# A decoder of six layers on one core: the order of variance and negative mean, the transfers of the negative maxima, and the expert and gate weights

## The diff under test

In every norm the variance plus epsilon is made first and the negative mean second; both now count on `var_ready`, and GpSimd waits for the first before the root and for the second before the product. In the attentions the transfer of the high part waits for `nqh_ready` alone, ahead of the wait for `nq_ready`, which now stands before the low part's. In the mixing layer four transfers of one partition each become two of two partitions (48 and 112, and 49 and 113). The experts' input weights (128 columns) and gate weights (8 columns) lie in one operand of 136 columns, and one product replaces two.

```diff
--- before.py
+++ after.py
@@ -341,13 +341,15 @@
                 for t in range(TT):
                     own(nc.vector.bn_aggr(self.mv[:, t, :], self.stats[:, t, :]))
                 own.wait()
-                own(nc.vector.tensor_scalar(self.negative[:], self.mv[:, :, 0], -1.0, None, ALU.mult))
                 nc.vector.tensor_scalar_add(self.var[:], self.mv[:, :, 1], EPS).then_inc(self.var_ready, 1)
+                nc.vector.tensor_scalar(self.negative[:], self.mv[:, :, 0], -1.0, None, ALU.mult
+                                        ).then_inc(self.var_ready, 1)
 
             def pool_root(self, pool, own, n):
-                pool.wait_ge(self.var_ready, n + 1)
+                pool.wait_ge(self.var_ready, 2 * n + 1)
                 own(nc.gpsimd.tensor_tensor(self.rstd[:], self.var[:], minus_half[:], ALU.pow))
                 own.wait()
+                pool.wait_ge(self.var_ready, 2 * n + 2)
                 nc.gpsimd.tensor_tensor(self.shift[:], self.negative[:], self.rstd[:], ALU.mult
                                         ).then_inc(self.rstd_ready, 1)
 
@@ -750,9 +752,9 @@
                         sp.dma_start(self.stack[32 * slot:32 * slot + 32, :, 4 * j:4 * j + 4, :], self.qk[rows, parts]
                                      ).then_inc(self.stack_in, 16)
                 yield
-                sp.wait_ge(self.nq_ready, n + 1)
                 sp.wait_ge(self.rest_ready, self.rest)
-                for i, part in enumerate((self.nq.high, self.nq.low)):
+                for i, (part, ready) in enumerate(((self.nq.high, self.nqh_ready), (self.nq.low, self.nq_ready))):
+                    sp.wait_ge(ready, n + 1)
                     sp.dma_start(self.stack[96 + i:97 + i, 0, :, :], part[0:H1, :]).then_inc(self.max_in, 16)
 
         ctx_parts = nc.dram_tensor("ctx_parts", (B, 2, P, S), F16, kind="Internal").ap()
@@ -918,11 +920,9 @@
                         sp.dma_start(self.k[64 * i + r:64 * i + r + 16, :, :],
                                      ctx_parts[n, part].rearrange("(g d) k -> d g k", d=HD2)).then_inc(s["k_in"], 16)
                 yield
-                sp.wait_ge(s["nq_ready"], n + 1)
-                for i in range(2):
-                    for p, part in enumerate((self.nq.high, self.nq.low)):
-                        sp.dma_start(self.q[64 * i + 48 + p:64 * i + 49 + p, :, :], part[16 * i:16 * i + 16, :]
-                                     ).then_inc(s["max_in"], 16)
+                for p, (part, ready) in enumerate(((self.nq.high, "nqh_ready"), (self.nq.low, "nq_ready"))):
+                    sp.wait_ge(s[ready], n + 1)
+                    sp.dma_start(self.q[48 + p:128:64, :, :], part[:, :]).then_inc(s["max_in"], 16)
 
             def pe(self, pe, banks, n):
                 s, b4 = self.s, self.b
@@ -968,7 +968,7 @@
                     if v < H2 // 2:
                         yield
                         if v == 0:
-                            pe.wait_ge(s["max_in"], 64 * (n + 1))
+                            pe.wait_ge(s["max_in"], 32 * (n + 1))
                             pe.wait_ge(s["v_ready"], n + 1)
                         banks.take(b4[0], b4[1])
                         for k in range(TT):
@@ -1585,9 +1585,9 @@
         class Experts:
 
 
-            def __init__(self, st, b, x, f_w, f_a, f_g, f_b, first_choice):
+            def __init__(self, st, b, x, f_w, f_ag, f_b, first_choice):
                 self.b, self.x = b, x
-                self.f_w, self.f_a, self.f_g, self.f_b, self.first_choice = f_w, f_a, f_g, f_b, first_choice
+                self.f_w, self.f_ag, self.f_b, self.first_choice = f_w, f_ag, f_b, first_choice
                 self.xn = sb(st, "lora_XN", [P, TT, D])
                 self.xt = Split(sb(st, "lora_XH", [P, DC, S], F16), sb(st, "lora_XL", [P, DC, S], F16))
                 self.norm = RowNorm(st, "lora", self.xn)
@@ -1620,10 +1620,8 @@
                         if n == 0:
                             pe.wait_ge(*weights_f.ready())
                         banks.take(b)
-                    product(bank[b][:, at:at + ER], [(xt(k, t), self.f_a.view(lambda t_: t_[:, k, :]))
-                                                     for k in range(DC)])
-                    last = product(bank[b][:, at + ER:at + ER + E], [(xt(k, t), self.f_g.view(lambda t_: t_[:, k, :]))
-                                                                     for k in range(DC)])
+                    last = product(bank[b][:, at:at + ER + E], [(xt(k, t), self.f_ag.view(lambda t_: t_[:, k, :]))
+                                                                for k in range(DC)])
                 last.then_inc(s["ag_ps"], 1)
                 banks.read_by(b, s["hw_ready"], n + 1)
                 yield
@@ -1800,8 +1798,7 @@
             xq_w = split_weight(l1, "xq_w", [P, DC, D])
             xo_w = split_weight(l1, "xo_w", [P, DC, D])
             f_w = split_weight(l1, "f_w", [P, DC, D])
-            f_a = split_weight(l1, "f_a", [P, DC, ER])
-            f_g = split_weight(l1, "f_g", [P, DC, E])
+            f_ag = split_weight(l1, "f_ag", [P, DC, ER + E])
             f_b = split_weight(l1, "f_b", [P, D])
             CT = split_weight(l1, "CT", [P, S])
             cross_xn = sb(l1, "cross_XN", [P, TT, D])
@@ -1815,7 +1812,7 @@
             cross = Attention("cross", (4, 5, 6), row, xq_w, xkv_w.view(lambda t_: t_[:, 0:1, :]),
                               xkv_w.view(lambda t_: t_[:, 1:2, :]), xo_w, cross_buffers, context=whole(CT),
                               context_ready=lambda n: (ct_in, 32 * (n - B + 1)), before=attn)
-            lora = Experts(l1, 7, row1, f_w, f_a, f_g, f_b, first_choice)
+            lora = Experts(l1, 7, row1, f_w, f_ag, f_b, first_choice)
             weights_a = Loader("l1a", [
                 (whole(w_bc), chunk(M["Wx_bc"])), (whole(w_db), chunk(M["Wx_delta"])), (whole(w_g), chunk(M["Wg"])),
                 (Split(g_b[:, :], g_b[P // 2:P, :]), M["bg"].partition_broadcast(P)), (whole(w_o), chunk(M["Wo"])),
@@ -1823,7 +1820,8 @@
                 [z[:, 8 * i:8 * i + 8, :].rearrange("p h t -> p (h t)") for i in range(3)], weights_0)
             weights_f = Loader("l1f", [
                 (whole(xq_w), chunk(M["xq"])), (whole(xo_w), chunk(M["xo"])), (whole(f_w), chunk(G["W"])),
-                (whole(f_a), chunk(G["A"])), (whole(f_g), chunk(G["g"])), (whole(f_b), G["B"])],
+                (f_ag.view(lambda t_: t_[:, :, 0:ER]), chunk(G["A"])),
+                (f_ag.view(lambda t_: t_[:, :, ER:ER + E]), chunk(G["g"])), (whole(f_b), G["B"])],
                 [cross.stack[:, i, :, :].rearrange("p h k -> p (h k)").bitcast(F32) for i in range(2)]
                 + [cross.space[:, 0:2048]], weights_a)
             cross.weights = weights_f
```

## The program it belongs to

```python
x = x + _L0_attn_ref(_layernorm(x), ...)             # 16 heads of 32, causal softmax attention
x = x + _L0_xattn_ref(_layernorm(x), ctx, ctx)       # 32 query heads of 16 on 8 heads of the context
x = x + _L0_ffn_ref(_layernorm(x), ...)              # block-quantised gate, up and down, 512 -> 2048 -> 512
x = x + _L1_attn_ref(_layernorm(x), ...)             # a scan over time of 32 heads x 128 states
x = x + _L1_xattn_ref(_layernorm(x), ctx, ...)       # 16 heads of 32, causal, keys and values from the context
x = x + _L1_ffn_ref(_layernorm(x), ...)              # 512 x 512 plus 8 low-rank experts of rank 16

def _layernorm(x, axis=-1, eps=1e-05):
    m = jnp.mean(x, axis=axis, keepdims=True)
    v = jnp.var(x, axis=axis, keepdims=True)
    return (x - m) / jnp.sqrt(v + eps)

# the last layer
out = x_flat @ W.T
logits = x_flat @ gate_w.T                           # 8 columns
probs = softmax(logits); topk_w, topk_idx = top_k(probs, 2)
topk_w = topk_w / sum(topk_w)
wmat = einsum('tk,tke->te', topk_w, onehot(topk_idx)) * 16
h = einsum('th,erh->etr', x_flat, A)                 # 128 columns
lora = einsum('etr,eor->to', h * wmat.T[:, :, None], B)
return out + lora
```

## The kernel as it stood

| what | value |
| --- | --- |
| median of three runs | 1605.75 us |
| profiled execution | 1603.94 us, span 1602.2 us |
| mean granted TensorE clock | 0.939 |
| TensorE matmuls busy | 1361.3 us, 85%, 13068 matmuls |
| VectorE busy | 1332.5 us, 83% |
| ScalarE busy | 1037.2 us, 65% |
| GpSimd busy | 428.2 us, 27% |
| chain that ended last | PE 47%, DVE 29%, ACT 10%, issue 7%, POOL 4%, DMA 1%, SPq 1% |
| the same chain by line, largest | PE L200 16%, DVE mix_NM L1079 4%, PE L1178 4% |
| idle of TensorE until mix_Q<-mix_NQL had landed | 4.3 us (weight loads) and 2.3 us (matmuls) |
| TensorE busy, 1100 to 1200, 1200 to 1300, 1300 to 1400, 1400 to 1500 us | 92.92, 95.42, 94.60, 92.33 us |

### Its profile

One profiled execution on the slowest core, in us unless ns is written; L12 is line 12 of the kernel. 1 busy time (PEld: TensorE's weight loads), 2 busy tenths in 40 slices (PEclk: granted clock), 3 DMA queues, 4 the chain that ended last, 5 costly groups with the idle time before them and its releaser, 6 DMA issues.

```text
span 1602.2 us, 32850 instructions
## 1 busy us (share of the span) xinstructions
PE 1361.3 (85%) x13068; PEld 745.7 (47%) x13068; DVE 1332.5 (83%) x1965; ACT 1037.2 (65%) x1884; POOL 428.2 (27%) x495
## 2 busy tenths in 40 slices
PE   3778878879899999898978767879999998999986
PEld 2454535344445453444443333446555555555643
DVE  6988989979879888887798899888788888978743
ACT  3244365465673865765695769886899788989431
POOL 1432141132240422321331240241222313122310
PEclk9697989799999999999999988889999999999988
DMA  6313122200201111002120003011020211101020
GB/s 223 93 54 93 34 68 68 74 15 1 75 15 41 36 41 42 21 22 54 63 89 28 1 1 132 20 41 44 2 71 13 59 39 33 41 5 44 2 81 27
DMA packets 54201, 76.24 MB, mean 48 GB/s; under 512 B 8480, under 2 KB 23840, under 8 KB 53536
## 3 DMA queue, kind: packets, MB, share of 16 engines
q1 hardware_dynamic: 54048, 74.14, 16.2%
HBM read 38.98 MB, written 9.44 MB: 30 GB/s over the span
## 4 chain that ended last, share of the span: by engine, by line
PE 47%; DVE 29%; ACT 10%; issue 7%; POOL 4%; DMA 1%; SPq 1%; ACTq 0%; DVEq 0%; POOLq 0%
PE bank L200 16%; DVE mix_NM L1079 4%; PE bank L1178 4%; PE bank L534 3%; DVE ssm_HS L1537 2%; PE bank L542 2%; PE bank L522 2%; PE bank L992 2%; PE bank L1204 2%; PE bank L557 2%; DVE ffn_m L1133 2%; PE bank L977 2%; POOL attn_P L737 2%; PE bank L495 1%; DVE ffn_Z L1142 1%
## 5 line engine op out<-in xcount | busy, mean ns | idle before, releaser
L1052 ACT ACTIVATE mix_P<-bank 128x512 f32<-128x512 f32 x256 | 142.3, 604 | 50.6 <-PE bank L977 50.2
L1079 DVE TENSOR_REDUCE mix_NM<-bank 128x2 f32<-128x512 f32 x256 | 162.8, 682 | 11.2 <-PE bank L952 10.4
L737 POOL TENSOR_SCALAR_AFFINE_SELECT cross_P<-cross_P 128x256 f32<-128x256 f32 x128 | 90.5, 717 | 272.9 <-ACT cross_P L642 272.4
L1296 POOL TENSOR_TENSOR ffn_room<-ffn_room 128x512 f32<-128x512 f32 x64 | 89.9, 1406 | 263.9 <-ACT ffn_room L1235 167.0
L1537 DVE TENSOR_TENSOR_SCAN ssm_HS<-ssm_DA,ssm_DD 128x1024 f32<-128x1024 f32 x64 | 150.3, 2348 | 10.1 <-ACT ssm_DD L1488 5.5
L737 POOL TENSOR_SCALAR_AFFINE_SELECT attn_P<-attn_P 128x256 f32<-128x256 f32 x128 | 89.6, 713 | 243.7 <-ACT attn_P L642 243.7
L1485 ACT ACTIVATE ssm_DA<-ssm_Z,A_T 128x255 f32<-128x255 f32 x256 | 110.9, 498 | 3.1 <-DVE ssm_HS L1537 2.7
L642 ACT ACTIVATE attn_P<-bank 128x384 f32<-128x384 f32 x128 | 63.8, 498 | 63.1 <-PE bank L523 62.7
L642 ACT ACTIVATE cross_P<-bank 128x384 f32<-128x384 f32 x128 | 62.6, 489 | 50.9 <-PE bank L523 50.5
L1543 DVE TENSOR_TENSOR ssm_HS<-ssm_HS,ssm_CS 128x1024 f32<-128x1024 f32 x64 | 82.0, 1281 | 0.9
L1460 ACT ACTIVATE ssm_Z<-bank 128x512 f32<-128x512 f32 x128 | 72.2, 599 | 13.4 <-PE bank L1374 12.8
(11 more groups left out here) (410 smaller groups left out, 4043.3 us busy)
## 6 DMA issues: line engine op xcount, KB each, us to landing
attn_stack<-attn_P SPq DMA_DIRECT2D x96, 128.0 KB, 2.4
cross_stack<-cross_P SPq DMA_DIRECT2D x96, 128.0 KB, 2.4
ffn_room<-f_gate SPq DMA_DIRECT2D x4, 1024.0 KB, 5.3
XR<-x SPq DMA_DIRECT2D x8, 512.0 KB, 6.8
ffn_room<-f_up SPq DMA_DIRECT2D x4, 1024.0 KB, 5.6
ffn_room<-f_down SPq DMA_DIRECT2D x4, 1024.0 KB, 4.9
x_mid<-XR SPq DMA_DIRECT2D x8, 512.0 KB, 3.0
XR<-x_mid SPq DMA_DIRECT2D x8, 512.0 KB, 3.7
```

What stands on the lines that cost most here:

```text
L737: nc.gpsimd.affine_select(out=diagonal, in_=diagonal, compare_op=ALU.is_ge, fill=0.0, base=0, pattern=[[0, 2], [1, P]], channel_multiplier ...
L1052: nc.scalar.activation(self.p[h % 8], bank[b4[h % 2]][:, :], ACT.Exp, scale=HD2 ** -0.5).then_inc(s["p_ready"], 1)
L1079: nc.vector.tensor_reduce(self.nm[:, t, 16 * i + 2 * g:16 * i + 2 * g + 2], bank[b4[u % 3]][:, :].rearrange("p (c k) -> p c k", c=2), AX.X ...
L1296: nc.gpsimd.tensor_tensor(self.inter[q % 2][:, 512 * (g % 2):512 * (g % 2) + 512], self.sg[g % 2], self.up[g % 2], ALU.mult).then_inc(s["i ...
```

## Expected

No one engine was taken to bound the kernel, but a chain 47% TensorE and 29% VectorE in fixed orders. Savings of 4.5 + 3.2 + 1.0 = 8.7 us, rounded down, gave 1597.5 us, range 1591.5 to 1603.

## On the chip

Change in run time: -0.33%.

| | before | after |
| --- | --- | --- |
| median of 20 runs | 1609.07 us (1603.79 to 1614.69) | 1604.51 us (1594.34 to 1608.55) |
| ratio | | 0.9967, 95% interval 0.9954 to 0.9979 |
| profiled execution | 1603.94 us, clock 0.939 | 1594.34 us, clock 0.944 |

By the ratio the kernel is 0.33% faster, about 5.3 us, with an interval of 3.4 to 7.4 us; the two medians lie 4.6 us apart. Two things need care. The time before moved too: its first three runs had a median of 1605.75 us, all twenty have 1609.07. And the execution that was profiled after is the fastest of its twenty, with the highest granted clock, so the 9.6 us between the two spans are not the gain.

What follows compares the result with a forecast made beforehand.

Steps and rivals of the forecast that it cites:

- the maxima: Mixing layer: high transfer leaves early, scores start 1.8 us sooner in four of eight elements; at most 7.3 us, 4.5 counted.
- the experts: Experts' input and gate products joined: 0.27 us saved per token tile, 16 times, 4.3 us; 3.2 us counted.
- the norms: Norms: root waits only for the variance, 0.09 us saved at 18 places on the chain; at most 1.6 us, 1.0 counted.
- 6.6 us of idle time: Mixing layer's maxima: TensorE's whole idle time put down to their transfer, part of it meeting the next wait once freed.
- TensorE is over 92% busy: Experts' stage, 1100 to 1500 us: the reason given for counting 3.2 us of the 4.3 us saved.
- The strongest way to the other side: Earlier scores displace other streams' work and two-row transfers land later, eating all savings: 1608 us; no separate chance given.

## Looking back

### Why the prediction had the right sign and too large a size

**The outcome and its main cause.** The change gives 0.33% (0.9967, 0.9954 to 0.9979), 5.3 us of 1609. Its largest part is the mixing layer's maxima: TensorE's wait for their last transfer fell from 2.35 us in four elements to 0.14, and with all the maxima transfers changed alone the ratio was 0.9971 (0.995 to 0.9993), against 0.9979 for the experts' operand alone (0.996 to 0.9997) and 0.9995 for the norms alone (0.9974 to 1.0015). These ratios overlap, and the medians alone would put the experts first (4.7 us against 4.3). What separates them is the mean granted clock of each run, which the time follows by 1.03 us per 0.001: at the same mean clock these are 3.2, 1.6 and 0.5 us, each within 1.0, and the first two differ by 1.6 (within 1.2). Their sum is 5.3 us. At the same clock the full change gave 5.5 us against the kernel before on the chip of these parts and 3.8 against it on a second chip, so the sum agrees with it no better than that. The prediction had 4.5, 3.2 and 1.0 us, 8.7 in all: too much in every term, most of all for the experts (by 1.6) and the maxima (by 1.3).

**The maxima: size wrong, mechanism right.** The prediction said that four transfers become two, that the scores of an element could start 1.8 us sooner, and that four landings on the chain make at most 7.3 us, of which 4.5 were counted. The landing did come sooner, and TensorE's wait for it, 2.35 us in four elements by its matmuls, fell to 0.14 us, in the first. The failed step is taking the length of a piece of the chain for what removing it is worth. TensorE works in a fixed order and would have reached that score only 0.3 to 0.6 us sooner in three of the four elements (1.1 in the first), because it had masks and score matmuls of the other attention ahead of it. In the third element the first score came 0.42 us sooner for a transfer issued 1.8 us sooner, and VectorE, busy throughout, began its next piece of the other attention at 5.74 us where it was 5.75. The prediction also added 4.3 us of idle weight loads to 2.3 us of idle matmuls as 6.6 us of idle time; they are two lanes of one engine in the same waits, and the matmuls' 2.3 us alone come close to what was to be had: all first scores together came 2.6 us sooner.

A part the single profile before did not show: in the eighth element that score waited in three of the five profiled kernels with four transfers there (0.83, 1.24 and 1.31 us), and in none of the three with two. In two of these the last landing took 3.20 and 3.27 us and not 1.88; in the third the first two took 2.7 and 2.8 us, and the third transfer went out 0.9 us later. In all three a 16 KB packet of the DMA queue that the profile calls instruction, 1.0 to 1.4 us long, lay over these landings; in the kernel before and the other one with four transfers no such packet did, and no landing of the maxima in the kernel before took over 2.0 us. This wait lasts: 32 us later, at full clock, the three kernels were 1.07, 1.13 and 0.65 us further behind than before it. The change does not keep the packet away. It issues the last transfer 0.55 us after the start of the low part where it was 2.25, so by an estimate even a landing of 3.27 us would come at 3.8 us, ahead of the score at 4.19; no trace shows that case. This may be why the measured 3.2 us are above the 2.6 read from one pair.

**The experts: right per tile, wrong in what of it counts.** The prediction counted 0.27 us a token tile, and the product of an element took 1.42 us at full clock where it took 1.94, so 0.26 us a tile. (Twelve matmuls of 8 columns stood 0.31 us together, 0.026 us each. The Trainium skill, "TensorE: Matmul & The Clock Gate", section "Back-to-back issue gap", gives an issue floor of about 25 ns for 1 to 64 columns; the trace agrees.) That TensorE is over 92% busy was then taken to mean that 3.2 of 4.3 us count. That is the step that failed here; 1.6 us were measured (within 1.0): over three elements at full clock 0.17 us stayed of 1.56 saved, with this part of the change alone. TensorE's pieces behind the product wait for ScalarE: transposes two pieces behind it for its normalised rows, and the score matmul after them for its exponential to free their bank. In the product followed in detail the score started 1.53 us after the product where it had started 1.00 us after it, so the 0.52 us saved there were spent in these waits. The Trainium skill, "Perfetto Trace Analysis", section "Optimization Strategies", says to work on the engines that block when the matmul engine is idle waiting for them; this wait on ScalarE is such a place, though no run here made the exponential faster. In the last element, with nothing beside it, 0.45 us stayed. The rest of the 1.6 us by times lies in stretches where the granted clock differed, and within their interval.

**The norms.** The forecast was 0.09 us at each of 18 norms, 1.0 us counted. The last norm gave 0.07 us; in two full-clock stretches with several norms the kernel with this part alone neither gained nor lost 0.03 us. The failed step is again to price a place on the chain by its own length: of 13 norms in these stretches GpSimd's root came 0.07 us sooner in eight, and in none of the ten where ScalarE's scaling is seen did that scaling start more than 0.03 us from where it did. No cost of the second wait was seen.

**The time itself.** 1597.5 us was forecast with 1591.5 to 1603 as the range, and 1604.51 was measured. 3.3 us of the 7.0 missed are not the change: the kernel before has a median of 1609.07 us in twenty runs and had 1605.75 in the three that were known. The other 3.7 us are the sizes above. The gain itself, 4.6 us by the medians, lies inside the 2.8 to 14.3 us that the range allowed from 1605.75, near its lower end. The strongest way to the other side, that two-row transfers land later and eat all, came true in part only: in the first element, where TensorE waits for the landing in both, the score starts 2.03 us after the last transfer's issue and started 1.93 after it, so a two-row transfer lands about 0.1 us later, against 1.1 to 1.9 us by which it is issued sooner.

**What the clock does to this reading.** The two profiles differ by 9.6 us, which looks like the forecast come true. But 4.8 and 5.7 us were gained in the first and last stretch, where the granted clock was 0.84 and 0.87, and 0.90 and 0.96, while 90.9 us at full clock became 90.5 and 158.0 (clock 1.00 and 0.99) stayed 158.0. By 1.03 us per 0.001 the two mean clocks, 0.939 and 0.944, account for about 5 of the 9.6 us. The higher clock is chance and not the change, as far as the means go: the twenty runs after have a mean clock of 0.9356, the kernel before 0.9347 in 35 runs and 0.9357 in 23 on a second chip, and alone it ran from 1603.71 to 1619.0 us with clocks from 0.940 down to 0.928.

**Open.** In the single traces the steps add up to some 2.7 us: 1.0 us at the first element's first score and 0.4 at the third's, 0.6 us at the fourth to sixth elements, 0.17 us at three experts' products and 0.45 us at the last, and 0.07 us at the last norm; where the eighth element waits, 0.7 to 1.1 us come on top. That the first and third elements' part lasts is not shown, as the granted clock differed there. Against the 5.5 us measured at the same clock on one chip, a part of the gain is not found in the traces; against the 3.8 on the other, little. The first element's maxima alone gave 0.9, the last seven's 0.3 and the softmax attentions' 0.9 us at the same clock, each within 1.0; the 2.1 us of their sum agree with 3.2 only within these intervals. How the gain divides among the elements is not settled.

### What to carry to other kernels

A piece on the chain of waits is worth the idle time that it causes on the engine that waits for it, measured at that instruction, and not its own length; lanes of one engine are not added. Where several streams are interleaved in fixed orders, look two or three pieces further on the same engine: if one of them waits for a bank or a result of another engine, the saving is spent there, even where the engine is 94% busy. With differences below half a per cent, cut both traces at the same instructions and compare stretches of equal granted clock before believing the difference of the spans; a clock of 1.00 over 400 us can hide 3.4 us at half of it.

### What the runs showed that was not expected

The granted clock moves the time by more than this change does. Over 103 runs of six kernels the mean clock lay between 0.928 and 0.944 and each 0.001 went with 1.03 us. With the maxima of the last seven elements changed alone the mean of 12 runs was 0.004 lower (0.9318 against 0.9357), which turned a change that is not clearly slower or faster at the same clock into a measured ratio of 1.0018; whether that was chance or the change's doing is open. The kernel before differed by 1.8 us between two chips at the same clock (within 0.8).

At the half level a transfer's wait can vanish: in the first element of the kernel before, where the clock fell at 208.7 us, TensorE waited 1.12 us for the maxima's landing, until 209.6 us, and not at all in two kernels where the clock had fallen at 201.5 and 205.0 us, though one of them still sent four transfers there. The clock is not the only difference: SyncE's queue was less far behind in that one, and its last transfer went out 2.6 us after the start of the low part and not 3.8.

The same transfer of the maxima landed after 1.88 us and, in the profiled execution of the kernel with the norms changed alone, after 3.20 us with a 512 KB load issued 0.69 us behind it:

```profile
872.23 3.20 DMA mix_Q<-mix_NQL
875.43 0.05 issue
875.48 0.41 PE bank L979 x4
```

In the kernel before, the same load followed at 0.68 us and the landing took 1.88 us, so the load alone does not explain it. What the slow landing had beside it is one packet of 16 KB, of the queue that the profile calls instruction, from 873.3 to 874.3 us. The DMA queues from 872 to 876 us (packets, MB, share of 16 engines):

```profile
q1 hardware_dynamic: 359, 0.54, 38.2%
q8 instruction: 1, 0.02, 1.6%
```

The other slow landings at this place had such a packet over them too: 3.27 us in the kernel with the experts changed alone, and two of 2.7 and 2.8 us with only the softmax attentions changed. Of all other landings of the maxima in these three traces and in the one before none took over 2.03 us. Two of those others ended within 0.25 us of such a packet's start and took 1.91 and 1.88 us. So the slow landing and the packet go together four times of four, but no run here moved the packet, and that it is the cause is likely and not shown.
